# Cross-attention on one core: the key mask as a bias of the exponential

## The edit

The last 512 keys of a batch are four tiles of 128 keys, 16 tiles in all. Sixteen small products count, for each key, how many queries mask it. From the counts come a bias for each key, which the exponential adds (ScalarE has one bias for each partition, and keys are on the partitions), and the sum of (count - 64) squared, which enters the flag: a count other than 0 or 128 sends the kernel down the general path. The two mask products of each unit in the short path go. The flag is computed later, from more terms, and some work moves from behind the flag to before it or the reverse; the maxima of later heads are spread over other units; some transposes of maxima, value projections and key-stacking DMAs change places. Several semaphores are merged.

```diff
@@ GpSimd
             prepare_mask(0)        # now mask_neg of one batch only
+            pool.tensor_scalar(mask_bf[:, :, :], mask_sb[:, :, NK - BLK:NK], 1.0, 1.0, ALU.mult, ALU.mult)\
+                .then_inc(mask_copied, 1)
...
             split_keys(1)
-            for b in range(1, NB):
-                prepare_mask(b)
...
+            prepare_mask(1)
             pool.wait_ge(flag_done, 1)
             with pool.If(pool.value_load(go_general[0:1, 0:1]) == 0):
+                split_keys(2)
+                prepare_mask(2)
+                prepare_mask(3)
+                negate_max(1, 0)
+                split_keys(3)
+                negate_max(1, 1)
+                add_rows()
                 for b in range(2, NB):
-                    split_keys(b)
-                for b in range(1, NB):
                     for part in range(2):
                         negate_max(b, part)
@@ ScalarE
             key_pairs(2)
+            act.wait_ge(tiles_counted, 1)
+            nc.scalar.activation(centred_squares[:, :], SB[0][:, 1, 0:TILES], ACT.Square, bias=col("half_count"))\
+                .then_inc(tiles_judged, 1)
+            nc.scalar.activation(mask_bias[:, :], SB[0][:, 1, 0:TILES], ACT.Copy, scale=-BIG * SCALE / P)\
+                .then_inc(tiles_judged, 1)
             act.wait_ge(masked_counted, 1)
-            nc.scalar.activation(open_terms[:, :], SB[0][0:1, 0, 0:MASK_COLS], ACT.Identity, scale=-float(P),
+            nc.scalar.activation(open_terms[:, :], SB[0][0:1, 0, 0:MASK_COLS + TILES], ACT.Identity, scale=-float(P),
...
-            key_pairs(3)
...
+            m_evac(0, 0)
             k_evac(1, SB[1][:, 0, :])
-            m_evac(0, 0)
+            key_pairs(3)
...
-                                         ACT.Exp, scale=SCALE).then_inc(unit_exp, 1)
+                                         ACT.Exp, scale=SCALE,
+                                         bias=mask_bias[:, KT * b + u % KT:KT * b + u % KT + 1]).then_inc(unit_exp, 1)
@@ VectorE
-                    if pair_no in (17, 25):
-                        normalise(pair_no // PAIRS - 2)
-                    if pair_no in (20, 28):
+                    if pair_no in (15, 23):
+                        normalise(pair_no // PAIRS - 1)
+                    if pair_no in (19, 26):
                         residual(pair_no // PAIRS - 2)
@@ TensorE
             score(3)
-            pe.wait_ge(flag_done, 1)
-            key_picks(3)
+            pe.wait_ge(mask_copied, 1)
+            pe.wait_ge(constants_set, 4)
+            for tile in range(TILES):
+                b, t = divmod(tile, KT)
+                last = MM(SB[0][:, 1, tile:tile + 1], mask_bf[:, b, P * t:P * (t + 1)], one_column[:, :], start=True,
+                          stop=True)
+            last.then_inc(tiles_counted, 1)
             score(4)
+            pe.wait_ge(tiles_judged, 2)
+            MM(SB[0][0:1, 0, MASK_COLS:MASK_COLS + TILES], square_scale[:, :], centred_squares[:, :], start=True,
+               stop=True).then_inc(masked_counted, 1)
             pe.wait_ge(k_pairs_ready, 3)
             k_project(1, SB[1][:, 0, :])
...
                             MM(SB[n % 2][:, e, S * i:S * (i + 1)], k_pair[b][rows_, p, P * t:P * (t + 1)],
...
-                    for e in range(2):
-                        last = MM(SB[n % 2][:, e, :], mask_bf[:, b, P * t:P * (t + 1)],
-                                  neg_id4[:, :, :].rearrange("p a s -> p (a s)"), start=False, stop=True,
-                                  skip_group_check=True)
...
+            turn_max(0, 0)
             pe.wait_ge(flag_done, 1)
+            key_picks(3)
+            k_project(2, SB[1][:, 1, :])
             with pe.If(pe.value_load(go_general[0:1, 0:1]) == 0):
...
                     def pairs_at(n):
-                        return [p for p in ([15, 16] if n == 8 else [n + 8]) if p < NB * PAIRS]
+                        return {8: [15], 10: [16], 11: [17, 18], 20: [26, 27]}.get(
+                            n, [n + 7] if 12 <= n <= 16 or 21 <= n <= 24 else [n + 6] if n in (18, 19) else [])
...
+                    if b == 2:
+                        unit(first + 1, pairs_at(first + 1), turn_late_half_early, placed=lambda: turn_out(b - 1))
+                        unit(first + 2, pairs_at(first + 2))
+                    else:
...
-                        unit(first + 5, pairs_at(first + 5), turn_first_half)
-                        unit(first + 6, pairs_at(first + 6), next_values)
+                        unit(first + 5, pairs_at(first + 5), next_values)
+                        unit(first + 6, pairs_at(first + 6), turn_first_half)
```

More of the change, by code:

```diff
@@ L51 @@
 COLUMN_MASKED = NB * 2 * P * MASKED_PAIR
+TILES = NB * (BLK // 128)
+SQUARED_COUNT = (P // 2) ** 2
 K_LEVEL = [0, 0, 0, 1, 1, 2]
@@ L66 @@
     + ["cb0", "cb1", "gn_w0", "gn_w1", "gn_b0", "gn_b1", "d0", "d1", "log_dt", "freq", "sgn",
-       "eps_ln", "eps_both", "root_back", "norm_floor", "all_masked"])}
+       "eps_ln", "eps_both", "root_back", "norm_floor", "all_masked", "half_count"])}
 NVEC = len(VEC)
@@ L252, in perceiver_kernel @@
         open_sum = sb("open_sum", [1, 1])
-        open_terms = sb("open_terms", [1, MASK_COLS])
+        open_terms = sb("open_terms", [1, MASK_COLS + TILES])
         go_general = open_sum[:, :].bitcast(I32)
         count_scale = sb("count_scale", [P, 1], BF16)
+        one_column = sb("one_column", [P, 1], BF16)
+        square_scale = sb("square_scale", [P, 1], BF16)
+        centred_squares = sb("centred_squares", [P, TILES], BF16)
+        mask_bias = sb("mask_bias", [P, TILES])
         q_pair = q_stack[:, 0:PAIRS, :]
@@ L286, in perceiver_kernel @@
         kst_filled = sem("kst_filled")
-        picks_set = sem("picks_set")
+        constants_set = sem("constants_set")
         k0_rest_taken = sem("k0_rest_taken")
@@ L368, in perceiver_kernel @@
         gn_stats_done = sem("gn_stats_done")
-        gn_mean_done = sem("gn_mean_done")
+        gn_averaged = sem("gn_averaged")
         gn_spread_done = sem("gn_spread_done")
-        gn_var_averaged = sem("gn_var_averaged")
         gn_rstd_done = sem("gn_rstd_done")
@@ L377, in perceiver_kernel @@
         x2_done = sem("x2_done")
-        ffn_done = sem("ffn_done")
         res_done = sem("res_done")
@@ L390, in perceiver_kernel @@
         decays_done = sem("decays_done")
-        count_scale_set = sem("count_scale_set")
         masked_counted = sem("masked_counted")
+        mask_copied = sem("mask_copied")
+        tiles_counted = sem("tiles_counted")
+        tiles_judged = sem("tiles_judged")
         kap_eliminated = sem("kap_eliminated")
@@ L538, in _ @@
                         sp.wait_ge(kst_filled, 2)
-                        stack_keys(k_pair[2], k_split[:, 2, :, :], k_stacked[2], range(11))
+                        stack_keys(k_pair[2], k_split[:, 2, :, :], k_stacked[2], range(7))
                     if n == 2:
-                        stack_keys(k_pair[2], k_split[:, 2, :, :], k_stacked[2], range(11, 2 * NTERM))
+                        stack_keys(k_pair[2], k_split[:, 2, :, :], k_stacked[2], range(7, 2 * NTERM))
+                    if n == 3:
                         sp.wait_ge(k_later_split, 3)
                         sp.wait_ge(kst_filled, 3)
-                        stack_keys(k_pair[3], k_split[:, 3, :, :], k_stacked[3], range(4))
-                    if n == 3:
-                        stack_keys(k_pair[3], k_split[:, 3, :, :], k_stacked[3], range(4, 2 * NTERM))
+                        stack_keys(k_pair[3], k_split[:, 3, :, :], k_stacked[3])
             with sp.Else():
@@ L647, in negate_max, with add_rows @@
                 pool.wait_ge(neg_max_done, 2 * b + part + 1)
-            split_keys(1)
-            for b in range(1, NB):
-                prepare_mask(b)
[L652 to L655, removed]
+            def add_rows():
+                pool.wait_ge(s_x, 16)
+                pool.wait_ge(s_rows_wo, 32)
+                for b in range(NB):
+                    pool.tensor_tensor(xb[:, b, :], x_sb[:, b, :], rows_sb[:, 1, :], ALU.add).then_inc(xb_done, 1)
+            split_keys(1)
+            prepare_mask(1)
             pool.wait_ge(flag_done, 1)
             with pool.If(pool.value_load(go_general[0:1, 0:1]) == 0):
+                split_keys(2)
[5 more added lines that the diff above has]
+                add_rows()
                 for b in range(2, NB):
-                    split_keys(b)
-                for b in range(1, NB):
                     for part in range(2):
@@ L663, in _ @@
             with pool.Else():
-                pool.nop()
+                prepare_mask(2)
+                prepare_mask(3)
+                add_rows()
             pool.nop()
@@ L852, in general_block @@
                 nc.scalar.activation(o_sb[:, 0, :], OT[:, :], ACT.Copy).then_inc(o_copied, 1)
+            m_evac(0, 0)
             k_evac(1, SB[1][:, 0, :])
-            m_evac(0, 0)
+            key_pairs(3)
+            act.wait_ge(tiles_judged, 2)
```

(70 more changed lines are left out.)

17 lines of the change are left out of this document (6 added, 11 removed).

## What the kernel has to compute

```python
x = x + xattn(layernorm(x), ctx, ctx, mask, Wq, bq, Wk, bk, Wv, bv, Wo, bo, 16)
...
def xattn(x_q, x_k, x_v, attn_mask, ...):          # x [4,128,128], ctx [4,2048,128], mask [4,128,2048] bool
    Q, K, V = ...                                   # [4,16,128,8], [4,16,2048,8], [4,16,2048,8]
    scores = jnp.einsum('bhqd,bhkd->bhqk', Q, K) * (1.0 / sqrt(8))
    scores = jnp.where(attn_mask[:, None, :, :], -jnp.inf, scores)
    A = jax.nn.softmax(scores, axis=-1)
    return jnp.einsum('bhqk,bhkd->bhqd', A, V)... @ Wo.T + bo
```

## Baseline

| | |
|---|---|
| time, median of 3 runs | 239.69 us (239.68 to 239.96) |
| time of the profiled execution | 238.77 us |
| span of its profile | 236.7 us |
| busy share of PE, DVE, ACT, POOL | 65%, 68%, 37%, 36% |
| mean granted TensorE clock | 0.851 of full speed |
| first unit's scores, last unit's exponential (start) | 24.94 us, 100.87 us |
| PE busy from 60 to 90 us (three windows of 10 us) | 9.39, 8.66, 9.30 us |

### Its profile

The page is one execution under the profiler, slowest core; times in us unless marked ns, Lnnn a source line. Parts: engine busy times, 40 slices in busy tenths (PEclk is TensorE's granted clock), DMA queues, the critical chain, the costliest instruction groups (busy, mean ns, idle before and its releaser), DMA issues.

```text
span 236.7 us, 5285 instructions
## 1 busy us (share of the span) xinstructions
PE 154.3 (65%) x2047; PEld 95.6 (40%) x2063; DVE 160.3 (68%) x516; ACT 87.9 (37%) x139; POOL 84.2 (36%) x169
## 2 busy tenths in 40 slices
PE   7699789878898996986989929600000000289982
PEld 2444234334544543455579929300000000168772
DVE  4849745547567441018895789967888888997671
ACT  3475458745465564535347362212400000000501
POOL 5492997020220220000000028897255956800000
PEclk9999979999999999799979976995555555579998
DMA  4911102420410000820000000000000000000001
GB/s 135 353 34 40 34 3 57 73 56 5 78 18 4 1 3 20 274 66 7 3 6 0 6 0 3 0 0 0 1 0 0 0 0 0 0 0 4 0 0 44
DMA packets 8492, 7.83 MB, mean 33 GB/s; under 512 B 1376, under 2 KB 7568, under 8 KB 8464
## 3 DMA queue, kind: packets, MB, share of 16 engines
q1 hardware_dynamic: 8176, 7.38, 11.3%
q10 hardware_dynamic: 288, 0.08, 0.1%
HBM read 4.98 MB, written 0.26 MB: 22 GB/s over the span
## 4 chain that ended last, share of the span: by engine, by line
PE 33%; DVE 33%; ACT 10%; issue 9%; POOL 8%; DMA 4%; SPq 1%; DVEq 0%; ACTq 0%
PE OT L1775 5%; PE SB L1755 5%; DVE dot_terms L1512 5%; DVE terms L1518 4%; PE SB L1752 4%; PE SA L1678 4%; DVE k_stack L1522 3%; DVE k_stack L1516 3%; DMA q_stack<-m_t 2%; POOL k_split L694 2%; DMA ctx_sb<-in_ctx_t 2%; ACT probs L865 2%; POOL k_split L697 2%; PE SB L1619 2%; DVE k_stack L1321 2%
## 5 line engine op out<-in xcount | busy, mean ns | idle before, releaser
L1730 PE MATMUL SA<-id_sb 128*128 128x256 bf16 x186 | 24.1, 290 | 51.5 <-POOLq L762 51.5
L1099 DVE CUSTOM_DVE_ANT_0 junk<-SA,mask_neg 128x512 bf16<-128x512 f32 x58 | 37.7, 689 | 27.9 <-PE SA L1678 27.8
L865 ACT ACTIVATE probs<-SB 128x1024 f32<-128x1024 f32 x32 | 32.8, 1024 | 26.6 <-PE SB L1755 26.6
L1730 PEld LDWEIGHTS SA<-id_sb 128*128 128x128 bf16 x186 | 19.2, 105 | 55.6 <-issue 52.5
L1775 PE MATMUL OT<-probs,v_ones 128*9 128x128 f32 x512 | 20.8, 282 | 0.6 <-ACT probs L865 0.6
L910 ACT ACTIVATE gn_ln<-gn_var_eps 128x8 f32<-128x8 f32 x1 | 0.2, 208 | 50.2 <-DVE gn_var_eps L1558 50.2
L1755 PE MATMUL SB<-neg_id,mask_bf 128*128 128x512 bf16 x48 | 16.5, 398 | 2.7 <-issue 2.7
L1752 PE MATMUL SB<-q_stack,k_stack 51*128 51x128 bf16 x256 | 13.1, 224 | 3.2 <-DMA q_stack<-m_t 3.0
L631 POOL TENSOR_SCALAR no_key<-head_maxima 128x8 f32<-128x8 f32 x6 | 1.5, 249 | 37.7 <-DVE head_maxima L1099 37.7
L1775 PEld LDWEIGHTS OT<-probs,v_ones 128*9 128x9 f32 x512 | 11.0, 91 | 8.9 <-issue 6.5
L1678 PE MATMUL SA<-k_stack,q_stack 48*128 48x512 bf16 x58 | 12.7, 393 | 1.1 <-DVE head_maxima L1099 0.9
(11 more groups left out here) (364 smaller groups left out, 351.2 us busy)
## 6 DMA issues: line engine op xcount, KB each, us to landing
k_stack<-k_split SPq DMA_DIRECT2D x24, 64.0 KB
mask_sb<-in_mask SPq DMA_DIRECT2D x1, 768.0 KB, 6.9
ctx_sb<-in_ctx_t SPq DMA_DIRECT2D x1, 768.0 KB, 7.9
q_stack<-q_split SPq DMA_DIRECT2D x12, 48.0 KB
k_f<-in_w_qry SPq DMA_DIRECT2D x1, 512.0 KB, 3.7
x_sb<-in_x SPq DMA_DIRECT2D x1, 256.0 KB, 3.2
ctx_sb<-in_ctx_t SPq DMA_DIRECT2D x1, 256.0 KB, 4.7
mask_sb<-in_mask SPq DMA_DIRECT2D x1, 256.0 KB, 5.3
```

The lines of the kernel that those rows point to most:

```text
L865: nc.scalar.activation(probs[:, n % 3, :, :], SB[n % 2][:, :, :].rearrange("p a (c s) -> p (a c) s", c=4), ACT.Exp, scale=SCALE).then_inc( ...
L1099: nc.vector.tensor_tensor_reduce(junk[:, n % 2, :], score_bank(PAIRS * b + p, e), mask_neg[:, b, :], 1.0, -3.0e38, ALU.add, ALU.max, head_ ...
L1730: MM(SA[1][:, 0:2 * P], id_half[:, 0:P], id_half[:, :], start=True, stop=True)
```

## Expected

The prediction took TensorE to bound the 32 attention units from about 25 to 102 us. With 12.5 us off, 2 back for waits and 1.5 back for the later flag, it forecast 9 us less: 230.7 us, range 227 to 235.

## Measured

Change in run time: +2.6%.

The changed kernel took 247.79 us (median of four runs, 244.30 to 251.18) beside 239.69 us before (237.72 to 239.96): slower, by 8.1 us. Two of its four runs, the profiled one among them, count as slow, and by its fast runs alone (244.30 and 246.63 us) it is slower by a ratio of 1.026 with a 95% interval of 1.014 to 1.038. The profiled execution after took 248.95 us (span 247.1 us, mean granted clock 0.790), the one before 238.77 us (236.7 us, 0.851).

The account below looks back on a forecast made before the run.

Parts of the forecast that it names:

- 12.5 us of mask products taken off: 32 attention units: dropping each unit's two mask products takes 12 to 13 us off the path, with short gaps before some.
- 2 us of waits uncovered: Later batches: shorter units uncover about half a us of the maxima's DMA latency each time; with moved transposes, 2 us back.
- 1.5 us for a later flag: Kernel start: counting products, activations and GpSimd's mask copies delay the flag, so the first unit starts 1.5 us later.
- the transposes now placed one unit later or earlier: Attention batches: moved transposes may wait too, the third batch's for GpSimd's negation; counted within the 2 us for waits.
- VectorE's maxima stay below TensorE's work: Attention units: VectorE's work on the maxima stays less than TensorE's; no time was put on it.
- What follows the attention is unchanged: Stages behind the attention units: they take as long as before, so no time is added or removed there.
- the case in which they only fill waits: Attention batches: maxima's chain already sets the pace, late flag adds 3 us, about 241 us; given little (slower overall 0.05).
- their 5% of the chain: Attention units: mask products hold 5% of the 236.7 us span, about 12 us; taken as evidence they do not merely fill waits.
- The bias should cost nothing: ScalarE's exponential in each unit: adding the bias costs no time, since the instruction keeps the same shape.

## Looking back

### Why the prediction was wrong

The forecast was 230.7 us, a gain of 9 us, from 12.5 us of mask products taken off, 2 us of waits uncovered and 1.5 us for a later flag. The kernel took 247.8 us, 8 us more than before.

**The main cause is the new order of the units, not the mask or the bias.** With the units' old order put back, and the bias and the late flag left in, the changed kernel took 240.2 us in place of 247.8. The new order put into the kernel before, with its early flag and with the mask products left out, took 247.1 us where the old order took 238.9. So by the medians the order costs about 8 us from either side; by the shortest run of each it is 5.3 us (244.3 against 239.0) and 6.6 us (242.2 against 235.6). The step of the prediction that failed first is the term of 2 us for waits that the shorter units uncover and for "the transposes now placed one unit later or earlier". The old order is no full protection: under the late flag two of its five runs took 248.5 us. The one that was profiled had the third batch at 17.8 us, short again, but the first took 29.3 us in place of the 23.7 us before, with the clock at half from 34 us on, for a reason that stays open.

**The wait for GpSimd's negation in the third batch was seen and priced too low.** The prediction names it and puts 2 us on all such waits. In the trace TensorE stood still for 2.58 us before that transpose and then ran 16 us at half clock; the batch took 24.6 us in place of 17.4. With this batch's maxima alone transposed as in the others it took 19.1 us, and the whole kernel 243.2 us (242.7 to 247.2). What was not reckoned is that the clock can be low behind such a wait. With 18 filler products in the wait the clock of that batch stayed at 1.00 and the batch took 19.0 us, in the one execution that was profiled; the median of that kernel, 247.3 us, shows no gain. Nor is this wait alone to blame for the clock: in the kernel before with the new order and no products the batch took 24.6 us as well, but its clock was low (0.53 from 70 to 72 us) before the wait for GpSimd began, behind 2.00 us of standing still at the batch's first unit. What share of the order's cost goes through the clock stays open.

The rest of the order's cost, some 3 us (243.2 against 240.2), is only located. In the second batch of the changed kernel one unit carries two pairs of heads for the maxima, with two banks for them. Timeline:

```profile
58.10 1.21 PE L1701 MATMUL SA<-k_stack,q_stack 48*128 48x512 bf16 x2 [0.47 <-DVE head_maxima L1122]
```

That wait is for VectorE to free a bank, and from the exponential at 56.77 us to the next went 4.09 us where the two before took 1.76 and 1.77; the statement that VectorE's maxima stay below TensorE's work held on average and not in this unit. The kernel before has a unit with two pairs as well, the first of this batch, with a wait of 0.88 us for the same reason and 3.53 us to the next exponential, so moving the pair can explain only the rest:

```profile
50.80 0.91 PE L1678 MATMUL SA<-k_stack,q_stack 48*128 48x512 bf16 x2 [0.88 <-DVE head_maxima L1099]
```

The first unit of the third batch also waits for the DMA of the first half of its maxima, whose transpose now comes one unit later: 0.98 us here, and up to 3.84 us in the six traces in the new order, against nothing in the kernel before and 1.18 us in the old order under the late flag. No run took these apart.

**The gain from the products was sized from their share of the chain, and that share is not what they were worth.** The prediction put 12.5 us on them. Taken out of the kernel before and nothing else changed, they gave 1.6 us (240.4 to 238.9), less than the spread of the runs; in the new order, with flag and bias in place, they were worth 3.9 us (251.7 us with them, 247.8 without). In the trace of the kernel before without them the last exponential came 8 us earlier, so the mechanism was right for the units, but 5.3 us went again behind them: TensorE issued two of four transposes 2.64 us late, for no cause that the profile names, and then ran 10 us at half clock. "What follows the attention is unchanged" was wrong. Whether each execution gives back as much is open, since one was profiled; the changed kernel shows no such late issue, so the 1.6 us may understate what the products are worth in it. The prediction also took their 5% of the chain as the sign against the case in which they only fill waits; they stood there with 5% and were worth 1.6 us.

Even in the units the products were worth nothing in the first batch (23.7 us with them, 24.3 without, the latter at a clock of 0.63 from 30 to 40 us where the former had 0.85). The single unit shows it where the clock was 1.00, before the change (38 to 45 us) and after it (38 to 46 us). Two exponentials, before and then after the change:

```profile
40.50 1.02 ACT L865 ACTIVATE probs<-SB 128x1024 f32<-128x1024 f32 x1 [0.17 <-PE SB L1755]
41.82 0.69 ACT L877 ACTIVATE k_stack<-MI,vec_sb 128x512 bf16<-128x512 f32 x1 [0.29 <-PE MI L1619]
42.68 1.02 ACT L865 ACTIVATE probs<-SB 128x1024 f32<-128x1024 f32 x1 [0.17 <-PE SB L1755]
```

```profile
40.80 1.11 ACT L885 ACTIVATE probs<-SB,mask_bias 128x1024 f32<-128x1024 f32 x1
42.37 0.69 ACT L898 ACTIVATE k_stack<-MI,vec_sb 128x512 bf16<-128x512 f32 x1 [0.47 <-PE MI L1642]
42.96 1.11 ACT L885 ACTIVATE probs<-SB,mask_bias 128x1024 f32<-128x1024 f32 x1
```

A unit takes 2.18 us before and 2.16 after, though TensorE has a pair of products less. ScalarE's copy of a key slot, the scores that read the slot, the values' products and the products that pick the next slot's keys follow each other in a ring, and the mask products stood beside it. TensorE's part of the ring after the change:

```profile
40.95 0.39 PE L1701 MATMUL SA<-k_stack,q_stack 48*128 48x512 bf16 x2 [0.46 <-ACT k_stack L898]
41.27 0.62 PE L1800 MATMUL OT<-probs,v_ones 128*9 128x128 f32 x16
41.72 0.61 PE L1642 MATMUL MI<-k_split,k_stack 128*32 128x512 bf16 x8
```

**"The bias should cost nothing" was wrong, and did not matter.** One exponential went from 1.02 to 1.11 us. The Trainium skill, page "ScalarE: Activation LUTs", section "What ACT_TABLE_LOAD costs", says that each pointer operand of one value per partition adds about 93 ns; the trace agrees, with 1113 against 1024 ns, 89 ns more. Taken off again in the changed kernel with the products put back, the bias gave 0.5 us (251.7 to 251.2), within the spread.

**The later start was right in kind and probably too small.** The first exponential started 1.84 us later in the changed kernel's trace, for 1.5 predicted. But in the traces of the five other kernels with the late flag it starts at 29.2 to 29.9 us, 3.3 us or more behind the 25.9 us of the kernel before. Late flag and bias together cost 1.3 us between the two kernels in the old order by the medians (240.2 and 238.9), and 3.4 us by the shortest run of each (239.0 and 235.6).

**The missing products do not cost time through the clock, as I first thought on seeing the result.** With the products back in the changed kernel the time rose to 251.7 us; without them the kernel before did not get slower.

### What to carry to other kernels

A line's share of the chain of waits was here far more than the line was worth (about 12 us of share, 1.6 to 3.9 us of gain): ask first whether the loop it stands in is closed by another ring, and what the stages behind it will do when they start earlier. When a unit gets shorter, every wait placed by hand (a transpose, a bank, a DMA) has to be set against the new length; an engine that works its list in order stands still when it reaches such a wait early, and in this case TensorE's clock was in some traces low for 10 us and more behind it. Time the removal and the reordering apart before the two are joined.

### What the runs showed of the hardware

The granted clock can stay low for long while TensorE is busy: in the changed kernel from 76 to 92 us it was 0.50 with PE busy for 14.58 of 16 us, right behind 2.58 us of standing still. In the old order under the late flag it was 0.50 from 34 to 66 us with PE busy for 28.88 of 32 us. The Trainium skill, page "TensorE: Matmul & The Clock Gate", section "A second HAM failure mode: psum-queue depth-cycling", tells of a kernel in which TensorE's short idle times between groups of products came so often that the clock swung between its two levels. The trace agrees in so far as low stretches stand behind such waits (0.50 from 58 to 68 us, a stretch that begins with a wait of 0.47 us for VectorE's maxima); but a wait of 0.98 us for a DMA, which ended at 71.8 us, had none right behind it (1.00 from 72 to 74 us).

The runs of one kernel can lie in two groups: the changed kernel in the old order had runs at 239.0, 239.5 and 240.2 us and two at 248.5 us, the first three at a mean granted clock of 0.80 to 0.82 and the last two at 0.77. A single profiled execution therefore shows where time can go, and not how much goes in the median.
